# A graph network kernel: TensorE products of no use ahead of the mask-and-rows products, and the edge count of layer one moved ahead of its first chunk

**Profiler page.** The page is one execution under the profiler, slowest core; times in us unless marked ns, Lnnn a source line. Parts: engine busy times, 40 slices in busy tenths (PEclk is TensorE's granted clock), DMA queues, the critical chain, the costliest instruction groups (busy, mean ns, idle before and its releaser), DMA issues. The chain is left out here.

```text
span 5969.3 us, 223106 instructions
## 1 busy us (share of the span) xinstructions
PE 4517.4 (76%) x98826; PEld 4202.0 (70%) x98826; DVE 4205.2 (70%) x5504; ACT 1348.1 (23%) x2283; POOL 4271.6 (72%) x4546
## 2 busy tenths in 40 slices
PE   4777778887876677777778787667777778887776
PEld 4777777776766577777777776557777777777765
DVE  7777767776765677777677776557777767776655
ACT  2222222222221222222222221122222222222212
POOL 5777776775777577777677777757777767776774
PEclk7887788887776778787888877768878787877777
DMA  2111111111111211111111111121111111111111
GB/s 71 29 29 29 30 30 32 34 34 26 35 35 33 52 29 29 30 29 32 28 34 33 32 34 31 31 51 29 30 30 29 30 27 34 33 34 33 35 33 42
DMA packets 276875, 200.42 MB, mean 34 GB/s; under 512 B 131475, under 2 KB 274182, under 8 KB 275462
## 3 DMA queue, kind: packets, MB, share of 16 engines
q0 software_dynamic: 144000, 110.88, 12.9%
q1 hardware_dynamic: 131974, 75.06, 4.6%
HBM read 179.17 MB, written 6.42 MB: 31 GB/s over the span
## 5 line engine op out<-in xcount | busy, mean ns | idle before, releaser
L854 POOL DMA_INDIRECT xg<-node_table,idx x4500 | 4254.3, 945 | 1529.3 <-issue 1348.9
L1222 PE MATMUL ps<-hp,work 128*128 128x33 bf16 x86688 | 2470.2, 185 | 1057.6 <-DVE work L1144 1000.2
L1222 PEld LDWEIGHTS ps<-hp,work 128*128 128x128 bf16 x86688 | 2403.7, 102 | 1194.3 <-issue 904.7
L1144 DVE TENSOR_TENSOR work<-xg,ps 128x1792 uint32<-128x1792 uint32 (+2 forms) x2016 | 3074.7, 1579 | 219.5 <-DMA xg<-node_table,idx 190.2
L1286 ACT COPY mk<-ps 128x462 f32<-128x462 f32 (+1 forms) x1128 | 929.1, 907 | 3174.6 <-PE ps L1222 3150.4
L1246 PE MATMUL ps<-mk,w 128*128 128x224 f32 (+2 forms) x5544 | 1015.8, 353 | 125.3 <-ACT mk L1286 125.3
L1246 PEld LDWEIGHTS ps<-mk,w 128*128 128x128 f32 x5544 | 983.2, 222 | 144.6 <-ACT mk L1286 67.9
L867 DVE SCALAR_TENSOR_TENSOR ps<-ps,hp 128x448 f32<-128x448 f32 x342 | 214.1, 626 | 883.3 <-ACT hp L1254 868.8
L1179 PE MATMUL ps<-w,ea 113*128 113x224 f32 x1368 | 438.1, 453 | 124.3 <-issue 62.7
L898 PE MATMUL ps<-key_oh,tab_pe 128*128 128x256 bf16 x3978 | 488.5, 286 | 40.1 <-DVE key_oh L889 38.3
L898 PEld LDWEIGHTS ps<-key_oh,tab_pe 128*128 128x128 bf16 x3978 | 405.5, 103 | 122.3 <-DVE key_oh L889 31.1
(11 more groups left out here) (137 smaller groups left out, 725.4 us busy)
## 6 DMA issues: line engine op xcount, KB each, us to landing
xg<-node_table,idx POOLq DMA_INDIRECT x4500
ea<-ea_t SPq DMA_DIRECT2D x342, 112.0 KB
keys<-key_rows SPq DMA_DIRECT2D x204, 64.0 KB
w<-w_b SPq DMA_DIRECT2D x3, 2112.0 KB, 15.1
idx<-src_t SPq DMA_DIRECT2D x337, 7.0 KB, 5.4
node_table<-mk SPq DMA_DIRECT2D x9, 384.0 KB, 2.5
local<-local_of_edge SPq DMA_DIRECT2D x2, 832.0 KB, 4.6
mk<-x_rows SPq DMA_DIRECT2D x1, 1664.0 KB, 6.3
```

The source lines that it names most:

```text
L854: nc.gpsimd.indirect_dma_start(out=xg[:, s * SUBS + q, t, :], out_offset=None, in_=table, in_offset=bass.IndirectOffsetOnAxis(ap=idx[:, s, ...
L1144: last = nc.vector.tensor_tensor(slot[:, a * SUB * w * PW:(a + 1) * SUB * w * PW].rearrange("p (t w c) -> p t w c", t=SUB, w=w), xg[:, n, ...
L1222: last = nc.tensor.matmul(ps[:, 2 * q + u // per, (u % per) * K1:(u % per + 1) * K1], xb[:, a, u, :], hp[:, s, b, q * SUB + t, :], start=m ...
```

**Timings so far.**

- time, median of 3 runs: 5953.6 us (5951.37 to 5962.45)
- the profiled execution: 5971.1 us, its span 5969.3 us, mean granted TensorE clock 0.788
- TensorE busy (PE): 4517.4 us, 76%
- VectorE busy (DVE): 4205.2 us, 70%
- GpSimd busy (POOL): 4271.6 us, 72%
- the gathers, line 854: 4500, 945 ns each
- TensorE idle ahead of the products of mask and rows, line 1222: 1057.6 us, of it 1000.2 us ended by VectorE's masked rows
- 1200 to 1300 us (layer 1, window 1): PE 81.44, DVE 76.11, POOL 75.61 us busy, clock 0.85
- 1400 to 1500 us (scatter, then count): PE 75.21, DVE 68.42, POOL 47.56 us busy, clock 0.74
- 2400 to 2500 us (layer 2, window 0): PE 79.51, DVE 64.63, POOL 75.62 us busy, clock 0.81
- 3800 to 3900 us (layer 2, window 2): PE 65.68, DVE 50.43, POOL 75.63 us busy, clock 0.73

**Computes.**

```python
# 6250 nodes, 200000 edges sorted by dst, HID = 32, EDGE_F = 16
h = relu(layernorm(x)) @ lin_in_w + lin_in_b; h = relu(h)
for i in range(3):
    he  = relu(edge_attr @ edge_w1[i] + edge_b1[i])             # (edges, 32)
    w_e = (he @ edge_w2[i] + edge_b2[i]).reshape(-1, 32, 32)    # one 32 x 32 matrix for each edge
    msg = einsum('eh,eho->eo', h[src], w_e)
    agg = segment_sum(msg, dst)
    cnt = segment_sum(ones, dst)                                # the same in all three layers
    h   = relu(agg / maximum(cnt, 1) + h @ root_w[i] + root_b[i])
z = h @ lin_out_w + lin_out_b
out = x + relu(z @ dec_w1 + dec_b1) @ dec_w2 + dec_b2
```

**Modification.** Ahead of each group of products of mask and rows TensorE makes `EXTRA[k]` fp32 products of the identity and 224 columns of a constant, into the PSUM bank that the group then overwrites: 3, 2, 2 and 4 of them for the windows 0 to 3. They come after the wait for ScalarE's copy of that bank and ahead of the wait for the masked rows. The count of edges is called ahead of window 0 of layer one on TensorE, VectorE and ScalarE, where it was called after window 1.

```diff
+EXTRA = [3, 2, 2, 4]
-COUNT_AFTER = 1
+EXTRA_W = 224
...
@@ VectorE
                     dve.wait_ge(iota_set, 1)
+                    if counting:
+                        count_dve(dve)
                     for k, (first, end, ng) in enumerate(WINDOWS):
...
                         scatter_dve(dve, k, *spans[k])
-                        if counting and k == COUNT_AFTER:
-                            count_dve(dve)
...
@@ TensorE
+                def extra_products(bank, n):
+
+                    for _ in range(n):
+                        nc.tensor.matmul(ps[:, bank, 0:EXTRA_W], ident[:, :], iota_g[:, 0:EXTRA_W],
+                                         start=True, stop=True)
...
                         he_products(n)
+                    if counting:
+                        count_pe(pe)
                     for k, (first, end, ng) in enumerate(WINDOWS):
...
                                     n = s * SUBS + q
+                                    pe.wait_ge(evac, i * GRING + (n + 1))
+                                    extra_products(2 * q, EXTRA[k])
                                     pe.wait_ge(xm_done, i * GRING + (n + 1 + GRING))
-
-                                    pe.wait_ge(evac, i * GRING + (n + 1))
...
                         scatter_pe(pe, k, end, *spans[k])
-                        if counting and k == COUNT_AFTER:
-                            count_pe(pe)
...
@@ ScalarE
                         he_middle(n)
+                    if counting:
+                        count_act(act)
...
                         scatter_act(act, k, *spans[k])
-                        if counting and k == COUNT_AFTER:
-                            count_act(act)
```

**Outcome.** The edit saved 0.52% of the run time.

The kernel after takes 5932.8 us (median of 7 runs, 5916.3 to 5942.9) against 5962.5 us for the kernel before in the same comparison: a ratio of 0.9948, 95% interval 0.9933 to 0.9964, or about 30 us less. The forecast was 89 us less.

A forecast was written before the change was run, and what follows sets the result against it. The prediction took GpSimd's gathers to bound the kernel, about 5620 us. From 5954 us it took 24 for the count, 60 for other waits and 6 for the layers' tails: about 5865 us, range 5800 to 5945 us.

The forecast's parts named there:

- the 66 us booked for the clock: In GpSimd's waits and the layers' tails: 60 us of waits and 6 us of tails were to go.
- The gathers bound the kernel, and what can be won is GpSimd's 162 us of waits: On GpSimd: 4500 gathers come to about 5620 us; only its 162 us of waits for VectorE can be won.
- The count's 24 us hide ahead of the first chunk: Ahead of layer one's first chunk: the ring is empty, 56 tiles give about 70 us of gathers, so all 24 us go.
- Three extra products fit into TensorE's waits of 1.36 to 2.49 us: In TensorE's waits for masked rows: three products cost 1.3 us at the full clock and just fit.
- The clock rises: On TensorE: extra products keep it busier, so a higher clock; it was 0.73 at 66 us busy in 100, 0.85 at 81.
- Of the other 124 us of waits half go, 60 us, and 6 us of the layers' tails: GpSimd's waits besides the longest, 162 less 37.5 us: half go, 60 us; each layer's tail gives 2 us, 6 us together.
- The scatter finds room: At the scatter behind window 0: at 72.3 us a chunk the ring fills by only 25 us in 11 chunks, leaving room.
- the 25 us forecast: In window 0: how far GpSimd's ring fills in 11 chunks, at 72.3 us a chunk against 70 us of gathers.
- The rival, extra products that overrun the wait at the low clock: In window 0: three products take 2.6 us, a chunk grows some 10 us, kernel near 6150 us; chance of slower 0.10.

**Why the prediction was right in direction and wrong in size.**

The forecast was 5865 us, 89 us below the 5954 us it started from; measured were 5932.8 us, about 30 us below the kernel before. The main cause of the 30 us is TensorE's higher granted clock, which the extra products brought: without the early count they gave 34.6 us (ratio 0.9949) at a mean clock of 0.923; the same instructions with 2 columns instead of 224 left the clock at 0.806 and gave nothing (ratio 1.0007, 0.9992 to 1.0023). The early count alone gave nothing (ratio 1.0005, 0.9995 to 1.0014). Two terms of the forecast's sum failed: the 24 us of the count, which came to nothing, and the 66 us booked for the clock, which came to 34.6.

Point by point:

- *The gathers bound the kernel, and what can be won is GpSimd's 162 us of waits.* Held. When one mask operation of three was taken off VectorE these waits fell to 8.8 us, and the kernel ended 100 us below the one with the extra products alone. (4500 times 945 ns and 0.31 us is 5648 us; the forecast's 5620 goes with the measured pitch of 1.249 us. Nothing hangs on it.)
- *The count's 24 us hide ahead of the first chunk.* This step failed. The ring was empty there, so GpSimd was not held at once, but with the early count alone VectorE began its first mask at 101.9 us instead of 75.7, while the gathers ran from 59.7 us. A lag only vanishes if the loop behind is faster than the gathers. In window 0 it is slower: 72 to 73 us a chunk against 69.9 us. So the lag was carried through eleven chunks to the scatter, where the ring was full. In that kernel GpSimd's wait behind window 1 fell from 37.5 to 14.8 us, the one behind window 0 rose from 18.6 to 26.2 us, 18.7 us of waits for late indices came up inside window 0, and layer one ended 3 us later. In the changed kernel, against the one with the extra products alone, it was 23.7 us less behind window 1, and 13.7 us more behind window 0 with 13.2 us of waits for indices. With the count left out altogether layer one ended 23 us earlier than with the extra products alone, so the 24 us were real; they were only moved. The forecast had both numbers, 72.3 and 70 us, and used them for the scatter alone.
- *Three extra products fit into TensorE's waits of 1.36 to 2.49 us.* Held where TensorE has such a wait: three took 1.38 us by the median, and its idle time ahead of the products of mask and rows fell from 1057.6 to 558.8 us. The first group behind a contraction has no wait ahead of it. There the extra products lie on VectorE's path, and the step from one mask to the next grew from 7.25 to 8.96 us in layer one and from 7.26 to 8.64 us in layer two. No run left them out of that group alone, so what they cost there is read from the timeline and not shown by an experiment.
- *The clock rises.* Held, from 0.788 to 0.917; in window 0 of layer two from 0.80 to 0.95. The Trainium skill, "TensorE: Matmul & The Clock Gate", Part 1, says that "the default state is throttled, and activity releases the throttle". The trace agrees: 0.80 in window 0 before, 0.95 with the added products of 224 columns.
- *Of the other 124 us of waits half go, 60 us, and 6 us of the layers' tails.* The mechanism was right and the size was off: the extra products gave 34.6 us in all, not 66. I called 72.3 us the pace of a chunk of window 0 at the full clock. That was a misreading: it is the distance between two contractions of the kernel before, in a stretch (2407.9 to 2480.2 us) where the granted clock was 0.78. A chunk took 72.3, 72.7 and 74.1 us in the three layers before, and 72.3, 71.7 and 71.9 us after, so it won nothing in layer one and 1 us a chunk in layer two. VectorE's masks, 5.87 us per half, set the segments. The clock reached only VectorE's waits for the hidden edge features: 15.3 us less over ten chunks of layer three, at 0.96 instead of 0.81 with the same instructions. The 6 us of the layers' tails were not there either. From the last gather of a layer to the first of the next it is 42.0 and 41.7 us before, 42.3 and 41.8 us after; from the last gather to the end 54.5 us and, in a second profile, 53.3 us before, 53.3 us after.
- *The scatter finds room.* It did not, even at the high clock. In layer 2 VectorE masks nothing for 44.1 us at the end of window 0, and 5.3 us more pass until GpSimd resumes. GpSimd filled its ring 38.5 us after the last mask, so of the ring's 64.9 us (52 gathers; in window 1 TensorE looks up the other four tiles of a chunk) 26.4 were taken already. That is the 25 us forecast, but a scatter needs 49.4 us of room, and 38.5 were left: the wait was 10.88 us. Nor was the ring nearly full at a scatter before the change: at the end of window 0 GpSimd was 23, 28 and 33 of 52 gathers ahead in the three layers, after it 32, 21 and 23. At the end of window 1 it was 33 to 36 ahead in both kernels, and in layers two and three it then waited 10.9 and 15.5 us before and 14.1 and 11.8 us after. So the higher clock took waits away behind window 0 of layers two and three and hardly any behind window 1.
- *The rival, extra products that overrun the wait at the low clock.* It did not come about as a whole, since the clock rose: in stretches of 100 us within window 0 it was 0.91 to 0.98. Behind the contractions, as said, the extra products do cost a part.

What stays open: layer three of the kernel before loses 1.4 to 2.7 us a chunk of window 0 more than its layers one and two (two profiles), and TensorE stands about 2 us at the start of each chunk for no reason the profile names (20.9 us in window 0 against 5.3 us in layer two, in a second profile 20.6 against 4.7). The kernel after does not have it there; the kernel without the count has it in layer three in spite of its high clock, with a chunk at 74.7 us. Other programs have it in other places or not at all, so the sizes of the layers in a pair of profiles mix it with the clock. The comparison of 224 with 2 columns has all instructions in the same places, but it is not quite free of it: such waits ahead of the products of mask and rows were 1.9 us in window 0 of layer three with 224 columns and 6.8 us with 2, and 8.9 against 17.7 us over the whole span. So of the gain put down to the clock up to 9 us may pass through them; whether they follow the clock, or the longer products, was not tried, and neither was what causes them.

**What to carry to other kernels.**

Work moved into a place where the engines wait is only hidden if the loop behind it is faster than what feeds it: compare the two paces (here 72 us a chunk against 70) before booking the gain. Filler work fits only where there is a wait: look at each place of the loop body, since one place without a wait (here behind the contraction) can take back what the others give. A higher TensorE clock is worth what the engine that sets the pace spends waiting for TensorE, not what TensorE spends busy, so read that engine's own waits first. And to price the clock by itself, keep the instructions and take away their columns.

**What was not expected of the hardware.**

With 2 columns instead of 224 the extra products left TensorE nearly as busy by the profile (614.8 us in 730, against 628.1 us in 717), yet the granted clock was 0.81 and not 0.96: a busy share does not tell which clock was granted, and the two must be read side by side. The unnamed waits of about 2 us at the start of a chunk, told above, come to some 15 us more over one window 0 than over another (20.9 against 5.3 us), and they change with edits elsewhere in the program.
